# Last layer norm: one block's variance by sum and squares on ScalarE, its normalisation and both blocks of the third sample on GpSimd

### What is the reference?

```python
def hypergraph_conv(x, adj, W, b):            # per sample: x [256, Din], adj [256, 256]
    H = (adj != 0)
    w = adj.reshape(N, -1)[:, :C]             # first row of adj
    Dn = 1 / (H @ w)                          # 0 where the sum is 0
    Be = 1 / H.sum(axis=1)
    m = Be * (H^T @ (x @ W^T))
    return Dn * (H @ m) + b

h = relu(hypergraph_conv(x, adj, W1, b1))     # 256 -> 512 features
h = layer_norm(h, gamma, beta)
y = hypergraph_conv(h, adj, W2, b2)           # 512 -> 256 features
out = _layernorm(x + (y + x))                 # over 256 features, eps 1e-5
```

### What was edited?

`LAST_SUMMED = {1}`: for block (3, 1) `add_up` also accumulates the sum of the row (`out_sum`). ScalarE makes the negative mean of it (`last_mean`) and sums the squares about the mean (`last_squares`), and takes the root of that; bn_stats and bn_aggr of this block are gone from VectorE. GpSimd normalises block (3, 1) (`normalise_last_out`), and both blocks of sample 2, of which ScalarE had block 0. On VectorE the statistics of block (3, 0) now follow its addition at once, and the order of the remaining small instructions is as in the diff. SyncE's store of sample 2 waits for both blocks from GpSimd.

```diff
--- before.py
+++ after.py
@@ -28,10 +28,10 @@
     Y_IN_BANK = {(2, 0), (2, 1)}
     Y_SCALED_AT_CUT = {3}
     EDGES_APART = (0,)
-    LAST_SUMMED = set()
+    LAST_SUMMED = {1}
     OUT_ROOTS = set()
     TURNED_BY_SP = (4, 4, 2, 2)
-    FINISHED_BY_POOL = (2, 1)
+    FINISHED_BY_POOL = 2
     assert C == B * P and D == B * P and (N, B) == (4, 2) and HB == QB
 
     ctx = ExitStack()
@@ -118,6 +118,7 @@
         minus_mean_o = sb("minus_mean_o", [P, N, B])
         shift_o = sb("shift_o", [P, N, B])
         std_o = sb("std_o", [P, B])
+        spare_squares = sb("spare_squares", [P, D])
         out_sum = sb("out_sum", [P, B])
         minus_last_mean = sb("minus_last_mean", [P, B])
         last_sq = sb("last_sq", [P, B])
@@ -206,6 +207,7 @@
         varo_made = sem("varo_made")
         minus_mean_made = sem("minus_mean_made")
         last_std_made = pair("last_std_made")
+        last_mean_made = pair("last_mean_made")
         last_squares_made = pair("last_squares_made")
         rstdo_made = sem("rstdo_made")
         last_rstdo_made = pair("last_rstdo_made")
@@ -269,10 +271,10 @@
                     sp.dma_start(turned[:, n % RING, i], blocks_turned[i * Q:(i + 1) * Q, n % RING]).then_inc(turn_landed[n], 16)
 
             def store(n):
-                for b in range(B):
-                    if (n, b) == FINISHED_BY_POOL:
-                        sp.wait_ge(other_fin_made, 1)
-                    else:
+                if n == FINISHED_BY_POOL:
+                    sp.wait_ge(other_fin_made, B)
+                else:
+                    for b in range(B):
                         sp.wait_ge(fin_made[b], n + 1)
                 sp.dma_start(out[n], res[:, n]).then_inc(stored, 16)
 
@@ -385,6 +387,12 @@
                 pool.wait_ge(shift_made, n + 1)
                 pool.tensor_scalar(res[:, n, b], res[:, n, b], rstd_o[:, n, b:b + 1], shift_o[:, n, b:b + 1],
                                    ALU.mult, ALU.add).then_inc(other_fin_made, 1)
+
+            def normalise_last_out(b):
+                pool.wait_ge(last_mean_made[b], 1)
+                pool.wait_ge(last_rstdo_made[b], 1)
+                pool.tensor_scalar(res[:, N - 1, b], res[:, N - 1, b], minus_last_mean[:, b:b + 1], rstd_o[:, N - 1, b:b + 1],
+                                   ALU.add, ALU.mult).then_inc(last_fin_made[b], 1)
 
             def out_rstd(n):
                 pool.wait_ge(varo_made, n + 1)
@@ -449,7 +457,9 @@
             out_var(2)
             out_rstd(2)
             out_shift(2)
+            normalise_out(2, 0)
             normalise_out(2, 1)
+            normalise_last_out(1)
 
         @block.scalar
         def _(act):
@@ -533,6 +543,15 @@
                 act.wait_ge(rstdh_made, n + 1)
                 act.wait_ge(y_done[b], n + 1)
                 act.activation(y_hi[:, n, b], y_of[b], ACT.Copy, scale=rstd_h[:, n, b:b + 1]).then_inc(yhi_made[b], 1)
+
+            def last_mean(b):
+                act.wait_ge(res_made[b], N)
+                act.activation(minus_last_mean[:, b:b + 1], out_sum[:, b:b + 1], ACT.Copy, scale=-1.0 / D).then_inc(last_mean_made[b], 1)
+
+            def last_squares(b):
+                act.wait_ge(last_mean_made[b], 1)
+                act.activation(spare_squares[:], res[:, N - 1, b], ACT.Square, bias=minus_last_mean[:, b:b + 1],
+                               accum_out=last_sq[:, b:b + 1]).then_inc(last_squares_made[b], 1)
 
             def last_root(b):
                 if b in LAST_SUMMED:
@@ -692,7 +711,8 @@
             normalise_out(1, 1)
             normalise_out(1, 0, waited=True)
             out_minus_mean(2)
-            normalise_out(2, 0)
+            last_mean(1)
+            last_squares(1)
             last_root(1)
             last_root(0)
             store_last(0)
@@ -981,13 +1001,10 @@
             out_moments(2, 0)
             out_moments(2, 1)
             add_up(3, 1)
-            out_stats(3, 1)
             add_up(3, 0, waited=True)
-            out_moments(3, 1)
             out_stats(3, 0)
+            out_moments(3, 0)
             invert_last_root(1)
-            out_moments(3, 0)
-            normalise_last_out(1)
             invert_last_root(0)
             normalise_last_out(0)
```

### What does the profiler show before the change?

The page is one execution under the profiler, slowest core; times in us unless marked ns, Lnnn a source line. Parts: engine busy times, 40 slices in busy tenths (PEclk is TensorE's granted clock), DMA queues, the critical chain, the costliest instruction groups (busy, mean ns, idle before and its releaser), DMA issues.

```text
span 52.5 us, 1112 instructions; the slowest of 8 cores (51.9 to 52.5 us)
## 1 busy us (share of the span) xinstructions
PE 46.1 (88%) x300; PEld 42.3 (81%) x300; DVE 42.4 (81%) x130; ACT 36.6 (70%) x96; POOL 38.1 (72%) x63
## 2 busy tenths in 40 slices
PE   2999999799999999999999999999999999991000
PEld 2998989687898889987998898999999999980000
DVE  0019258999999999999999969999999694969930
ACT  1906873995989999999999927993335917692600
POOL 5004180999841599999999998899989899978200
PEclk9999999999999999999999999999999999999995
DMA  0198798999810029700781039200491000143172
GB/s 0 45 389 183 222 297 273 314 300 320 305 54 12 6 35 197 173 0 0 142 206 52 0 37 294 69 12 0 65 287 54 0 0 0 47 153 158 66 277 99
DMA packets 5045, 6.75 MB, mean 129 GB/s; under 512 B 560, under 2 KB 3248, under 8 KB 5040
## 3 DMA queue, kind: packets, MB, share of 16 engines
q1 hardware_dynamic: 4176, 5.90, 39.6%
q10 hardware_dynamic: 864, 0.79, 4.5%
HBM read 3.54 MB, written 1.05 MB: 87 GB/s over the span
## 4 chain that ended last, share of the span: by engine, by line
PE 77%; DVE 11%; POOL 3%; ACT 2%; issue 2%; DVEq 0%; POOLq 0%
PE s_ps L999 26%; PE z_ps L999 21%; PE a_ps L999 8%; PE y_ps L999 8%; PE a_ps L1005 8%; PE o_ps L999 4%; DVE skip L825 2%; DVE y_lo L738 2%; DVE skip L842 1%; POOL rstd_o L391 1%; DVE HT L705 1%; DVE bn_o L830 1%; ACT skip L598 1%; PE o_ps L1090 1%; PE y_ps L1094 1%
## 5 line engine op out<-in xcount | busy, mean ns | idle before, releaser
L366 POOL TENSOR_TENSOR t_lo<-turned,t_hi 128x512 fp32r<-128x512 f32 x8 | 10.3, 1297 | 0.3 <-ACT t_hi L584 0.3
L316 POOL TENSOR_TENSOR x_lo<-x_in,x_hi 128x512 fp32r<-128x512 f32 x4 | 5.2, 1294 | 1.3 <-ACT x_hi L484 1.3
L1005 PE MATMUL a_ps<-ones 128*128 128x128 f32 x24 | 5.2, 391 | 1.0 <-POOL HTb_lo L395 1.0
L705 DVE TENSOR_SCALAR_CACHE_REDUCE HT<-adj_in 128x256 fp32r<-128x256 f32 x8 | 3.0, 413 | 3.7 <-DMA adj_in<-adj_t 3.7
L778 DVE SCALAR_TENSOR_TENSOR pre<-z_ps,dn,b_all 128x512 f32<-128x512 f32 x8 | 5.9, 742 | 0.1
L333 POOL TENSOR_TENSOR skip<-x_in,b_half 128x512 f32<-128x512 f32 x4 | 5.2, 1292 | 0.8 <-ACT b_half L488 0.8
L1005 PEld LDWEIGHTS a_ps<-ones 128*128 128x128 f32 x24 | 4.8, 296 | 1.0 <-POOL HTb_lo L395 1.0
L584 ACT ACTIVATE t_hi<-turned 128x512 fp32r<-128x512 f32 x8 | 5.0, 623 | 0.6 <-DMA turned<-blocks_turned 0.6
L787 DVE STREAM_TRANSPOSE blocks_turned<-hid 128x512 f32<-128x512 f32 x8 | 5.3, 691 | 0.0
L999 PE MATMUL z_ps<-w1t_hi,a_hi 128*128 128x512 f32 x16 | 5.1, 418 | 0.0
L999 PE MATMUL z_ps<-w1t_lo,a_hi 128*128 128x512 f32 x16 | 4.7, 395 | 0.0
(11 more groups left out here) (123 smaller groups left out, 154.0 us busy)
## 6 DMA issues: line engine op xcount, KB each, us to landing
turned<-blocks_turned SPq DMA_DIRECT2D x12, 128.0 KB, 2.7
x_in<-x SPq DMA_DIRECT2D x4, 256.0 KB, 7.1
adj_in<-adj_t SPq DMA_DIRECT2D x3, 256.0 KB, 7.1
out<-skip SPq DMA_DIRECT2D x3, 256.0 KB, 2.1
w_affine<-w2t_gamma_beta SPq DMA_DIRECT2D x1, 516.0 KB, 8.4
w1t_in<-w1t SPq DMA_DIRECT2D x2, 256.0 KB, 5.7
turned<-blocks_turned ACTq DMA_DIRECT2D x4, 128.0 KB, 3.2
b_all<-b_b SPq DMA_DIRECT2D x1, 256.0 KB, 7.0
```

The source lines that it names most:

```text
L316: pool.tensor_tensor(x_lo[:, n], x_in[:, n], read(x_hi[:, n]), ALU.subtract).then_inc(xlo_made, 1)
L366: pool.tensor_tensor(by_quarter(t_lo[:, n % RING, b]), by_feature(n, b), by_quarter(read(t_hi[:, n % RING, b])), ALU.subtract).then_inc(tl ...
L705: dve.tensor_scalar(HT[:, n, e], adj_in[:, n, e], 0.0, FEW, ALU.not_equal, ALU.add, accum_out=counts[:, n, e:e + 1]).then_inc(ht_made[e], 1)
L1005: pe.matmul(a_ps[:, RING - 1, 0, 0:P], ones[:], ones[:], start=True, stop=True)
```

### What were the times without the change?

| | |
|---|---|
| median of 2 runs | 54.62 us (54.34 to 54.9) |
| profiled execution, its own time | 54.29 us |
| its span, slowest core | 52.5 us (cores 51.9 to 52.5) |
| granted TensorE clock, median of each die | 0.968, 0.988 |
| busy: PE, DVE, ACT, POOL | 46.1, 42.4, 36.6, 38.1 us |
| last matmul ends | 47.5 us |
| last DMA issued | 50.35 us |

### What was expected?

With TensorE finished by 47.5 us, the tail on VectorE, ScalarE, GpSimd and three last stores bounds the end; the engines' gain is used up by later, denser stores. Sum 0 within about 0.2 us: 54.6 us, range 54.1 to 55.1.

### Did it help?

New time over old: 1.0042, so close to no change.

| | before | changed |
|---|---|---|
| median of all runs | 54.43 us (42 runs) | 54.68 us (43 runs) |
| ratio of changed to before, 95% interval | | 1.0042 [1.0027, 1.0057] |
| profiled execution: own time, span | 54.29, 52.5 us | 54.70, 52.9 us |
| spans of the eight cores | 51.9 to 52.5 us | 52.2 to 52.9 us |

The changed kernel is slower by 0.42%, some 0.23 us: small, but clear of zero. TensorE ends where it did: at 47.32 us before and 47.26 us after on core 0. So the tail behind it has to be read, and from here on distances are counted from the end of the last matmul.

What follows compares the result with a forecast made beforehand.

Steps and rivals of the forecast that it cites:

- its last term: Tail stores: after the first burst, the other two, together 256 KB, follow from 51.0 without a gap, about 0.7 us, ending at 51.7.
- step 5: After the last byte: the prediction states no term here; it only has the stores' data end at 51.7 us again.
- Sample 2's store goes out 0.5 us later: GpSimd normalises both blocks of sample 2, 0.56 us each from 48.35; its 256 KB store goes out at 49.5, not 48.98.
- The last block 1 is stored 0.3 us later, beside the last store: GpSimd normalises block 1 of the last sample from 49.5 to 50.05; its store is issued 0.3 us later, beside the other.
- The last store is issued 0.2 us earlier: Block 0's root on ScalarE ends at about 49.45 instead of 49.68; last store issued near 50.15, 0.2 us earlier.
- The data of the two last stores take 0.7 us: Two last stores, together 256 KB, move from 51.0 without a gap in about 0.7 us at the same rate, ending at 51.7.
- its own first term: First data burst of the three tail stores: about 0.75 us, from 49.7 before the change, from about 50.25 after it.

### Why was the prediction wrong?

It said 54.6 us, a change of "0 within about 0.2 us"; the kernel became slower by 0.42% [0.27%, 0.57%], 54.43 to 54.68 us. It had named the mechanism, that later and denser stores use up what the engines give back, and missized its last term. That 54.68 us lie so near the forecast 54.6 is luck: the forecast started from 54.62 us, the median of two runs of the kernel before, which came to 54.43 us with 42 runs.

**Main cause.** The change turns three spaced stores into one dense block, and the last store waits in it. The last store of the kernel is issued 0.20 us earlier (2.66 instead of 2.86 us after the last matmul) but takes 2.30 instead of 1.75 us to land, so that the tail, from the last matmul to the end, grows from 5.01 to 5.38 us. Half of that growth is data that end 0.18 us later; the other half lies behind the last byte and stays unexplained (step 5). The queues of core 0 show the wait: the last store's first bytes moved 1.2 us after its issue, when those of the stores ahead were nearly through, and 0.8 to 0.9 us after it in the kernel before. Left without the store of the last block 1 the changed kernel has a tail of 5.02 us, without that of sample 2 one of 5.21, without both 4.88 (the last block 1 is the block of the last sample that is stored first); the kernel before keeps its 5.01 us with or without the store of sample 2. Timed, the changed kernel took 1.0042 [1.0027, 1.0057] of the time of the kernel before; without the store of the last block 1, timed in another session, it took 0.9979 [0.9959, 1.0000].

Step by step:

1. *Sample 2's store goes out 0.5 us later.* Right: on core 0 it was issued 1.96 us after the last matmul instead of 1.49, and over the cores its data began 2.74 us after the last matmul instead of 2.23, since GpSimd does 1.09 us of normalisation in a row where GpSimd and ScalarE had shared it.
2. *The last block 1 is stored 0.3 us later, beside the last store.* Right, within 0.05 us: GpSimd began it only when its own two other blocks were done, and the store was issued 2.50 us after the last matmul instead of 2.25, now 0.15 us ahead of the last one instead of 0.6 us.
3. *The last store is issued 0.2 us earlier.* Right in size (2.86 to 2.65 us on core 0), but by luck, as two errors cancel. ScalarE was faster than forecast: the squares of 256 elements took 0.51 us with the accumulator read of 0.19 mostly inside, and the two roots overlapped, so block 0's root was done 1.67 us after the last matmul where I had 1.95. And VectorE's last normalisation took 0.71 us, not 0.41, in the one case where GpSimd's normalisation of block 1 started within 0.02 us of it.
4. *The data of the two last stores take 0.7 us, "at the same rate", and end where they did.* **This step failed.** The block of all three stores began as forecast, 2.74 us after the last matmul, and ended at 4.41 us where the forecast had 4.2 and the kernel before 4.23. The two last stores, 256 KB, measured 0.93 us by themselves, with the store of sample 2 left out (in slices of 0.1 us, medians of the cores). The 0.7 us were too short in two ways. They are some 370 GB/s, the rate of the first hump with sample 2's rows of 2 KB, and the same line of the trace had the humps of 1 KB rows at about 338 GB/s: 262 KB at that rate are 0.78 us. And they left out the slices at either end of the data in which the rate rises and falls, the rest up to 0.93. (Even by its own first term, 0.75 us for as many bytes, the same rate would not give 0.7.)
5. *The end follows the last byte by what it did before.* **Assumed in silence, and it may have failed as well.** From the last byte to the landing it was 0.40 us before and 0.57 in the changed kernel, as medians of eight cores. With one of the two other stores left out it was 0.56 and 0.59, with the last store alone 0.39; but with sample 2's store in two halves it was 0.44 and with only sample 2's late store added to the kernel before 0.45, though the last two stores followed each other without a gap in both. Between the cores of one kernel it goes from 0.3 to 0.6 us. So neither the size of this term nor its cause is shown.

The last byte comes 0.18 us later than before and the landing follows it 0.17 us later, together 0.35 us, against 0.37 us measured in the tail. The time of the slowest core grew by about 0.23 us, and by the time alone the first of the two would do for most of it.

"DMA: Bandwidth & Descriptors" of the Trainium skill, section "Issuing engines are not separate DMA queues", says that transfers started by ScalarE and by SyncE end up on the same 16 DMA engines, and that a second issuer saves only issue time. This case agrees: the last store went through ScalarE's queue and still landed 0.35 us earlier when SyncE's store just ahead of it was left out (2.30 to 1.95 us). The same page, section "Latency and other measured facts", says that the round trip of the receipt to the target memory makes up most of a DMA's fixed cost, and that this cost is smaller when the memory is lightly loaded. The 0.40 us before and 0.57 us in the changed kernel from last byte to landing go that way, the 0.44 and 0.45 us of the two kernels named last do not, and no run here separates the receipt from anything else behind the last byte.

What stays open: the part behind the last byte, and the size of the effect in the time. One profile for each kernel carries the tails, each on eight cores; the timed intervals of the runs with sample 2's store left out or split (1.0023 [0.9975, 1.0071] and 1.0046 [0.9999, 1.0094]) are too wide to confirm theirs. No run issues the last store earlier and leaves the two before it where they were, so the gain that ScalarE's and VectorE's part of the change would bring alone was not measured.

### What carries over to other kernels?

Where a kernel ends in stores, the tail is read in two parts: when the last store is issued, and what its bytes find ahead of them. Work that is moved to hasten the last block but delays the stores before it fills the dips between them; count all bytes from the first of these stores, at the rate that the trace shows for rows of that size and with the slices in which it rises and falls, and let the end be the later of the two. In this kernel the earlier issue of the last store gained nothing, as the store just ahead of it went out 0.25 us later: even with sample 2's store left out the end came at 5.21 us after the last matmul, instead of 5.01 in the kernel before.

### What did the runs show of the hardware?

**Row size and rate.** Stores with 2 KB for each partition moved at some 350 to 450 GB/s in the middle of their hump, stores with 1 KB at about 338 GB/s, in every kernel and on the same core. When the store of sample 2 was made in two halves, with 1 KB for each partition, its first half moved at 328 to 348 GB/s on core 0, so it is not this store's place in the kernel that made it faster. Nor is it its size: in the changed kernel the two last stores, as many bytes in a row, kept to about 338 GB/s.

**VectorE and GpSimd.** The same `TENSOR_SCALAR` of 256 fp32 elements on VectorE took 0.41 us in the kernel before and 0.71 us in the changed one, where GpSimd worked on another such operation from 49.18 to 49.73: VectorE ended at 49.87, 0.14 us after GpSimd. With both blocks of sample 2 on GpSimd and the rest as before, VectorE's began at 49.26 while GpSimd's ran until 49.45, and took 0.41 us. "SBUF — State Buffer" of the Trainium skill, section "Who interferes with whom", says that such an operation on VectorE can need a pair of ports that it shares with GpSimd, and that whichever is issued first holds them for its whole instruction while the other is blocked. By the start times of the trace neither case comes out so: in the first VectorE's operation started 0.02 us ahead of GpSimd's and was the one that took longer, in the second it started 0.19 us before GpSimd's ended and lost nothing. That the two engines hindered each other in the first is likely, not shown. It did not decide the outcome, since the stores' bytes moved without a gap in the changed kernel and an earlier last issue would have found the same block ahead of it (argued from the bytes, not tried).

**The accumulators.** The sum taken along with VectorE's addition cost nothing that can be seen: 0.48 us as without it, and a read of 0.08 us (47.44 to 47.52 on core 0), at whose start the next addition already began.
